# Two-group lead for the experts across loop boundaries, a routing table partly on GpSimd, and a combination shared by three engines

## The chip, the cores and the metric

The kernel runs on one core of one Trainium2 chip. The core has a matrix engine (TensorE, PE in the profile, with its weight loads as PEld), VectorE (DVE), ScalarE (ACT), GpSimd (POOL) and a queue engine (SyncE, SP), and 16 DMA engines that move data between the chip's memory (HBM) and the on-chip memory (SBUF). PE writes to a small accumulator memory, PSUM. The metric is the device time of one execution in microseconds.

## The reference, cut to what matters

The program is two layers of a perceiver over x, 16 batches of 64 tokens of 256 features (1024 tokens in all). Each layer is a cross attention to a context of 1601 tokens per batch, a self attention and a feed-forward block. All but the last block is untouched here. That last block is a mixture of 64 experts, of which each token takes 6, and each expert takes at most 64 tokens, in the order of the tokens:

```
scores = softmax(xf @ gate_w.T); topk_w, topk_idx = top_k(scores, 6)
pos    = rank of a (token, expert) pair among the pairs of its expert     # pairs with pos >= 64 are dropped
buf_tok[e, pos], buf_w[e, pos] = token, weight                            # 64 experts x 64 slots
gx  = xp[buf_tok]                                                         # rows of the normed tokens
hid = silu(gx @ W_gate[e]) * (gx @ W_up[e])                               # 96 wide
eo  = (hid @ W_down[e]) * buf_w
out = x + scatter_add(eo by token) + shared expert(xf)
```

## The kernel before, in words

The program is one function with one block of straight code and loops for each engine; the engines meet only through semaphores, and the order of the work on each engine is the order in which its block is written. Nothing is scheduled by a tool. The chip's memory holds a buffer `xn_dram` with the normed tokens and a buffer `y_dram` with a row for each pair of token and choice (`expert_rows` in the trace).

**Routing** (PE lines 1026 to 1065, DVE 1845 to 1902). PE computes the logits, DVE the softmax, the eight best experts of each token (`best1`, `at1`) and the one-hot rows `hot1` (line 1864; 8 token tiles x 6 choices x 64 experts = 3072 elements per partition). DVE then counts the chosen experts (`chosen`, line 1867, a reduction over the 6 choices), multiplies the shared expert's halves (line 1876, four times), and fills two more columns of the table `routed`: the one-hot row times the token's row (line 1878) and times the pair's number (line 1879). PE ranks the pairs with a triangular matrix (`pos`, line 1045). DVE turns ranks into one-hots over slots (`at_slot`, lines 1884 to 1887), and PE multiplies those with `routed` to get for each slot the token and the pair (`inverse`, line 1053). Six small DVE operations turn that into gather and scatter indices, and `slots_ready` releases POOL.

**Expert loop.** 64 experts run in 16 groups (NG) of 4 (EG). Buffers for weights, gathered rows and outputs are rings of 4 (RING), and the loops of PE, ACT, DVE and SP are `Fori` loops of 4 turns with 4 groups in each. For each group:

- POOL (`take_rows`, line 2044) gathers the group's 256 rows in two indirect DMAs (line 2048) and later scatters its outputs in two more (line 2061).
- PE transposes the rows (`slots_to_features`, line 1078), makes gate and up (`gate_up`, line 1090) and the down projection (`down`, line 1102).
- ACT copies the transposed rows out of PSUM (line 1334), applies the silu (line 1340) and copies the outputs into the ring `eo` (line 1346). DVE multiplies gate and up (line 1909).
- SP loads the weights of group n+4 once `gate_up` and `down` of group n are done (lines 2139 and 2142).

Inside a loop turn PE works one group ahead: the transposes of r+1, `gate_up` of r, `down` of r-1. The turn ends with `down` of the fourth group, and the next turn begins with the transposes of its first group, so nothing is ahead across that boundary. POOL's block is written out for all groups. After four gathers it goes, for each n, through: the scatter of group n (it waits for ACT's copy, `eo_ready`), the gather of group n+4 (it waits until PE has transposed group n, `gxT_filled`), and then a wait for the scatter of n-1 to land, upon which ACT may use that output buffer again (`eo_free`).

**Combination.** When all scatters have landed, SP loads `y_dram` by token tile into 4 buffers `yb` (line 2164; loads 4 to 7 wait for DVE), and DVE adds each tile's 6 rows, weighted, to x (line 1919, six operations per tile, each waiting for the one before). SP stores each finished tile (line 2167).

## Time and profile before

| what | value |
|---|---|
| median of 3 runs | 2175.77 us (2175.01 to 2177.19) |
| the profiled execution, its own time | 2168.67 us |
| its span, first to last instruction | 2166.9 us |
| busy share of the span | PE 88%, DVE 62%, ACT 36%, POOL 36% |
| mean granted clock of PE | 0.923 |
| the stage that the change touches | from 1978 us to the end |

How to read it: times in the profile count from the first instruction. A row of a timeline gives start, length, engine, line, operation, what it writes and reads, and in brackets how long the engine was idle before it and what ended that. A PE matmul's length is modelled, since matmuls overlap. "Granted clock" is the share of full speed that PE was allowed. For an indirect DMA, POOL's row is the time in which POOL makes the transfer, not the transfer; "to landing" is from issue to the arrival of its semaphore. Line numbers are those of the kernel before.

### The profile page before, as it was taken

How to read it: one execution, taken by the hardware profiler on the slowest of the kernel's cores; microseconds unless marked ns; L12 is line 12 of the kernel's file. 1: busy time of each engine (PE TensorE's matmuls, PEld its weight loads, DVE VectorE, ACT ScalarE, POOL GpSimd, SP SyncE). 2: the span in 40 equal slices, each digit the busy share in tenths (PEclk: the TensorE clock that was granted, in tenths of full speed). 3: DMA queues.
4: the chain of work that ended last, by engine and by line, in shares of the span. 5: the costliest groups of instructions: out<-in, count | busy, mean ns of one | idle time of the engine just before them, and what ended most of it. 6: DMA issues, size and time to landing. Idle time of an engine off the chain costs nothing.

```text
span 2166.9 us, 37407 instructions
## 1 busy us (share of the span) xinstructions
PE 1915.0 (88%) x12774; PEld 1418.8 (65%) x12886; DVE 1340.1 (62%) x2518; ACT 782.2 (36%) x1411; POOL 776.1 (36%) x544
## 2 busy tenths in 40 slices
PE   5999999999999999999999999866797699995872
PEld 3677777777777777777777777643534467773762
DVE  5676776776776776776667766658614655557104
ACT  3444444444444454454454454302210132221120
POOL 3435535445444544544454454216001000000461
PEclk9999999999999999999999999888898889997776
DMA  7011110111110110011111110110002000003574
GB/s 279 21 42 30 50 41 30 50 41 30 50 41 30 36 54 30 30 50 34 37 40 40 41 39 2 57 34 1 1 0 97 1 1 1 1 1 107 160 236 155
DMA packets 50617, 109.48 MB, mean 51 GB/s; under 512 B 8546, under 2 KB 24251, under 8 KB 49933
## 3 DMA queue, kind: packets, MB, share of 16 engines
q1 hardware_dynamic: 47500, 100.63, 14.2%
q0 software_dynamic: 3072, 8.26, 1.2%
q8 instruction: 28, 0.46, 0.1%
q14 instruction: 17, 0.13, 0.0%
HBM read 96.42 MB, written 12.58 MB: 50 GB/s over the span
## 4 chain that ended last, share of the span: by engine, by line
PE 71%; DVE 13%; issue 8%; ACT 3%; POOL 2%; DMA 2%; DVEq 0%; ACTq 0%; POOLq 0%; SPq 0%
PE psum L667 9%; PE psum L691 8%; PE psum L571 6%; PE psum L572 6%; PE psum L573 6%; PE psum L532 5%; PE psum L685 4%; PE psum L615 4%; PE psum L662 3%; PE psum L948 3%; DVE arena L1450 2%; PE psum L878 2%; PE psum L1090 2%; DVE keys_parts L1489 2%; POOL arena L2032 2%
## 5 line engine op out<-in xcount | busy, mean ns | idle before, releaser
L2018 POOL TENSOR_TENSOR arena<-arena 128x1024 f32<-128x1024 f32 x144 | 347.8, 2415 | 165.3 <-ACT arena L1197 164.7
L1450 DVE TENSOR_REDUCE arena<-psum 128x1 f32<-128x512 f32 x400 | 270.2, 687 | 152.6 <-PE psum L615 146.7
L667 PE MATMUL psum<-q_hi,keys_parts 128*128 128x256 f32 (+1 forms) x832 | 291.1, 374 | 0.0
L1197 ACT ACTIVATE arena<-psum 128x512 f32<-128x512 f32 (+1 forms) x416 | 240.4, 595 | 127.4 <-PE psum L667 102.2
L1184 ACT ACTIVATE arena<-arena 128x256 f32<-128x256 f32 (+1 forms) x209 | 87.3, 418 | 524.5 <-DVE arena L1507 524.5
L691 PE MATMUL psum<-arena 128*128 128x256 f32 (+1 forms) x832 | 235.2, 405 | 0.0
L667 PE MATMUL psum<-q_lo,keys_parts 128*128 128x256 f32 (+1 forms) x832 | 213.0, 278 | 0.0
L2007 POOL TENSOR_TENSOR arena<-arena 128x256 f32<-128x256 f32 (+1 forms) x176 | 130.0, 739 | 198.9 <-DVE arena L1512 198.6
L615 PE MATMUL psum<-keys_parts,q_max 128*128 128x512 f32 (+1 forms) x528 | 198.2, 406 | 3.0 <-DVE arena L1450 2.6
L1489 DVE TENSOR_TENSOR keys_parts<-arena,keys_parts 64x512 fp32r<-64x512 f32 (+1 forms) x272 | 155.2, 570 | 67.7 <-ACT keys_parts L1147 63.6
L571 PE MATMUL psum<-w_hi,ctx_hi 128*128 128x512 f32 (+1 forms) x418 | 187.2, 448 | 3.0 <-ACT keys_parts L1147 3.0
L1934 POOL TENSOR_TENSOR rstd<-vareps,minus_half 128x8 f32<-128x8 f32 x6 | 9.9, 1646 | 464.4 <-DVE vareps L1370 464.4
L572 PE MATMUL psum<-w_lo,ctx_hi 128*128 128x512 f32 (+1 forms) x418 | 175.0, 419 | 0.0
L691 PEld LDWEIGHTS psum<-arena 128*128 128x128 f32 (+1 forms) x832 | 140.9, 189 | 52.0 <-issue 41.2
L573 PE MATMUL psum<-w_hi,ctx_lo 128*128 128x512 f32 (+1 forms) x418 | 172.5, 413 | 0.0
L667 PEld LDWEIGHTS psum<-q_lo,keys_parts 128*128 128x128 f32 (+1 forms) x832 | 153.8, 185 | 12.4
L1147 ACT ACTIVATE keys_parts<-psum,cols 64x512 fp32r<-64x512 f32 (+1 forms) x272 | 158.9, 584 | 1.7
L667 PEld LDWEIGHTS psum<-q_hi,keys_parts 128*128 128x128 f32 (+1 forms) x832 | 157.6, 189 | 2.2
L1419 DVE TENSOR_TENSOR ctx_lo<-arena,ctx_hi 128x1024 fp32r<-128x1024 f32 x68 | 137.6, 2026 | 20.4 <-ACT ctx_hi L1133 20.4
L685 PE MATMUL psum<-arena 128*32 128x128 f32 (+1 forms) x3328 | 134.0, 279 | 0.0
L1507 DVE TENSOR_SCALAR arena<-psum 128x256 f32<-128x256 f32 (+1 forms) x209 | 87.5, 419 | 67.1 <-PE psum L691 45.5
L571 PE MATMUL psum<-ctx_hi,w_hi 128*128 128x512 f32 (+1 forms) x272 | 108.6, 399 | 22.4 <-DVE arena L1512 14.8
(283 smaller groups left out, 3508.2 us busy)
## 6 DMA issues: line engine op xcount, KB each, us to landing
arena<-in_ctxT SPq DMA_DIRECT2D x48, 512.0 KB, 4.4
arena<-in_ctx SPq DMA_DIRECT2D x48, 512.0 KB, 3.6
arena<-in_w_gu SPq DMA_DIRECT2D x16, 768.0 KB, 6.6
expert_rows<-zeros SPq DMA_DIRECT2D x8, 768.0 KB, 9.3
arena<-in_w_dn SPq DMA_DIRECT2D x16, 384.0 KB, 6.0
arena<-expert_rows SPq DMA_DIRECT2D x8, 768.0 KB, 5.5
arena<-in_w_q SPq DMA_DIRECT2D x1, 2048.0 KB, 8.1
arena<-in_w_o SPq DMA_DIRECT2D x1, 2048.0 KB, 14.6
```

Of the source, the lines that this page charges most:

```text
L571: nc.tensor.matmul(dst, sh, mh, start=(k == 0), stop=False)
L572: nc.tensor.matmul(dst, sh, ml, start=False, stop=False)
L573: mm = nc.tensor.matmul(dst, sl, mh, start=False, stop=(k == KC - 1))
L615: mm = nc.tensor.matmul(bank[:, r * n:(r + 1) * n], q_max[:, g, 2 * j:2 * j + 2, :].rearrange("p h q -> p (h q)"), keys_parts[:, g, 512 * ...
L667: mm = nc.tensor.matmul(sbank[0:n, c, g * 4 * S:(g + 1) * 4 * S], keys_parts[:, 2 * c + g, t * P:t * P + n], part[:, 2 * c + g].rearrange( ...
L685: nc.tensor.matmul(obank[32 * j:32 * j + 32, at:at + P], Vt[t % 2][0:n, (4 * c + j) * 32:(4 * c + j + 1) * 32], PT[t % 2][0:n, c, j * P:(j ...
L691: mm = nc.tensor.matmul(gbank[:, c * D:(c + 1) * D], ctxt[0:n, t, c * P:(c + 1) * P], fk[t % 2][0:n, :], start=(t == 0 and c == 0), stop=( ...
L1147: ins = nc.scalar.activation(keys_parts[half, 2 * c + u, at], kbank[q][c][half, 0:n], ACT.Identity, bias=bias[half])
L1197: nc.scalar.activation(PT[t % 2][0:n, c], sbank[0:n, c], ACT.Exp).then_inc(s["exp_done"], 1)
L1450: ins = nc.vector.tensor_reduce(maxq[:, u:u + 1, q], bank[:, 0:n], AX, ALU.max)
L1489: ins = nc.vector.tensor_tensor(keys_parts[there, 2 * c + u, at], k_full[c][here, 0:n], keys_parts[here, 2 * c + u, at].bitcast(F32), ALU. ...
L2018: nc.gpsimd.tensor_tensor(accP[0:n], accP[0:n], PT[t % 2][0:n], ALU.add).then_inc(s["acc_done"], 1)
```

## The change

Five things change. (1) PE and ACT work two groups ahead, across the loop's boundaries: a prologue transposes groups 0 and 1 and does `gate_up` of 0, a loop of 3 turns does for each group i the transposes of i+2, `gate_up` of i+1 and `down` of i, and the last four groups are written out behind it. DVE's and SP's loops stay. (2) POOL gathers five groups before its first scatter, and then for each n gathers n+5 before it scatters n; an output buffer is freed when the scatter of n-2 has landed, at the end of turn n. (3) The two products of the table `routed` move from DVE to POOL, behind a semaphore `hot_ready`; PE waits for them (`routed_ready`) before `inverse`. (4) The reduction that counts chosen experts becomes three additions. (5) The combination has 8 buffers; tiles 1, 4 and 6 are weighted by ACT and summed by POOL, the other five stay with DVE.

```diff
@@ buffers
-        yb = [Carve(at_temporary)([P, K1, D])] + [carve([P, K1, D]) for _ in range(3)]
+        hot_sums = kv_sum[:].rearrange("p c b e -> p (c b e)")[:, 0:NT * E1 * 3 // 2].bitcast(BF16).rearrange("p (i k e) -> p i k e", k=3, e=E1)
+        yb = [carve([P, K1, D]) for _ in range(4)]
+        carve = Carve(at_temporary)
+        yb += [carve([P, K1, D]) for _ in range(4)]
+        BY_POOL = (1, 4, 6)
@@ PE
             pe.wait_ge(onehots_ready, 1)
+            pe.wait_ge(routed_ready, 2)
...
-            with pe.Fori(0, NG // RING) as it:
-                slots_to_features(0)
-                for r in range(RING):
-                    if r + 1 < RING:
-                        slots_to_features(r + 1)
-                    gate_up(r)
-                    if r >= 1:
-                        down(r - 1)
-                down(RING - 1)
+            slots_to_features(0, 0)
+            slots_to_features(0, 1)
+            gate_up(0, 0)
+            with pe.Fori(0, NG // RING - 1) as it:
+                for i in range(RING):
+                    slots_to_features(it, i + 2)
+                    gate_up(it, i + 1)
+                    down(it, i)
+            for i in range(RING):
+                if i + 2 < RING:
+                    slots_to_features(NG // RING - 1, i + 2)
+                if i + 1 < RING:
+                    gate_up(NG // RING - 1, i + 1)
+                down(NG // RING - 1, i)
@@ ACT, behind the same loop
+            for i in BY_POOL:
+                act.wait_ge(y_loaded[i], 16)
+                for k in range(K1):
+                    nc.scalar.activation(yb[i][:, k], yb[i][:, k], ACT.Identity, scale=best1[:, i, k:k + 1]).then_inc(y_weighted, 1)
@@ DVE
-                nc.vector.tensor_reduce(chosen, hot1.rearrange("p i k e -> p i e k"), AX, ALU.add).then_inc(chosen_ready, 1)
+            dve.sem_inc(hot_ready, 1)
+            link(nc.vector.tensor_tensor(hot_sums, hot1[:, :, 0:3, :], hot1[:, :, 3:6, :], ALU.add))
+            link(nc.vector.tensor_tensor(chosen, hot_sums[:, :, 0, :], hot_sums[:, :, 1, :], ALU.add))
+            nc.vector.tensor_tensor(chosen, chosen, hot_sums[:, :, 2, :], ALU.add).then_inc(chosen_ready, 1)
...
-            nc.vector.tensor_scalar(routed[:, :, 1, :], routed[:, :, 0, :], rowid[:], None, ALU.mult)
-            last = vsteps.mark(nc.vector.tensor_tensor(routed[:, :, 2, :], routed[:, :, 0, :],
-                                                       pairid[:].rearrange("p i k -> p (i k)").unsqueeze(2).to_broadcast([P, NT * K1, E1]), ALU.mult))
...
-            for i in range(NT):
+            for i in [i for i in range(NT) if i not in BY_POOL]:
@@ POOL
+            pool.wait_ge(hot_ready, 1)
+            nc.gpsimd.tensor_tensor(routed[:, :, 1, :], routed[:, :, 0, :], rowid[:].unsqueeze(1).to_broadcast([P, NT * K1, E1]),
+                                    ALU.mult).then_inc(routed_ready, 1)
+            nc.gpsimd.tensor_tensor(routed[:, :, 2, :], routed[:, :, 0, :],
+                                    pairid[:].rearrange("p i k -> p (i k)").unsqueeze(2).to_broadcast([P, NT * K1, E1]),
+                                    ALU.mult).then_inc(routed_ready, 1)
...
+            pool.wait_ge(gxT_filled, 1)
+            take_rows(RING)
             for n in range(NG):
+                if n + 1 + RING < NG:
+                    pool.wait_ge(gxT_filled, n + 2)
+                    take_rows(n + 1 + RING)
                 pool.wait_ge(eo_ready, n + 1 + 2)
...
-                if n + RING < NG:
-                    pool.wait_ge(gxT_filled, n + 1)
-                    take_rows(n + RING)
-                if n >= 1:
-                    pool.wait_ge(eo_stored[(n - 1) % RING], 32 * ((n - 1) // RING + 1))
+                if n >= 2:
+                    pool.wait_ge(eo_stored[(n - 2) % RING], 32 * ((n - 2) // RING + 1))
                     pool.sem_inc(eo_free, 1)
+
+            done = 0
+            for i in BY_POOL:
+                pool.wait_ge(y_weighted, K1 * (BY_POOL.index(i) + 1))
+                for part, other in ((yb[i][:, 0:3], yb[i][:, 3:6]), (yb[i][:, 0], yb[i][:, 1]), (yb[i][:, 0], yb[i][:, 2]),
+                                    (x[:, i, :], yb[i][:, 0])):
+                    if done:
+                        pool.wait_ge(combined_pool, done)
+                    nc.gpsimd.tensor_tensor(part, part, other, ALU.add).then_inc(combined_pool, 1)
+                    done += 1
@@ SP
-                if i >= 4:
-                    sp.wait_ge(combined, K1 * (i - 3))
-                sp.dma_start(yb[i % 4], y_of_tile[i][0:K1].rearrange("k p d -> p k d")).then_inc(y_loaded[i % 4], 16)
+                sp.dma_start(yb[i], y_of_tile[i][0:K1].rearrange("k p d -> p k d")).then_inc(y_loaded[i], 16)
```

The order on the engines at three places, first before, then with the change (whose line numbers are its own). In the rows, `arena` is the large SBUF buffer from which most tiles are carved, `kv_sum` and `yT` are buffers used again for temporaries, `iota` holds 0 to 63.

DVE in the routing, from the one-hot rows to the slot one-hots, before:

```order
L1864 TENSOR_TENSOR arena<-iota,arena 128x48x64
L1867 TENSOR_REDUCE yT<-arena 128x512
L1876 TENSOR_TENSOR arena<-psum,arena 96x512 x4
L1878 TENSOR_SCALAR arena<-arena,rowid 128x48x64
L1879 TENSOR_TENSOR arena<-arena,pairid 128x48x64
L1884 TENSOR_TENSOR kv_sum<-arena,psum 128x3072
L1886 TENSOR_REDUCE arena<-kv_sum 128x48
L1887 TENSOR_TENSOR arena<-iota,arena 128x3072
```

and with the change:

```order
L1887 TENSOR_TENSOR arena<-iota,arena 128x48x64
L1890 TENSOR_TENSOR kv_sum<-arena 128x1536
L1891 TENSOR_TENSOR yT<-kv_sum 128x512
L1892 TENSOR_TENSOR yT<-yT,kv_sum 128x512
L1901 TENSOR_TENSOR arena<-psum,arena 96x512 x4
L1906 TENSOR_TENSOR kv_sum<-arena,psum 128x3072
L1908 TENSOR_REDUCE arena<-kv_sum 128x48
L1909 TENSOR_TENSOR arena<-iota,arena 128x3072
```

The reduction is replaced by three additions, of 1536, 512 and 512 elements, and the two products with `rowid` and `pairid` are gone from between the shared expert's products and the ranks.

POOL from the last rstd on, before (a piece; the pattern of two scatters and two gathers repeats until the last eight scatters):

```order
L1934 TENSOR_TENSOR rstd<-vareps,minus_half 128x8 x2
L2048 DMA arena<-normed_rows,arena 128x256 x8
L2061 DMA expert_rows<-arena 16384x256 x2
L2048 DMA arena<-normed_rows,arena 128x256 x2
L2061 DMA expert_rows<-arena 16384x256 x2
L2048 DMA arena<-normed_rows,arena 128x256 x2
L2061 DMA expert_rows<-arena 16384x256 x2
```

and with the change:

```order
L1954 TENSOR_TENSOR rstd<-vareps,minus_half 128x8 x2
L2073 TENSOR_TENSOR arena<-arena,rowid 128x48x64
L2075 TENSOR_TENSOR arena<-arena,pairid 128x48x64
L2068 DMA arena<-normed_rows,arena 128x256 x12
L2092 DMA expert_rows<-arena 16384x256 x2
L2068 DMA arena<-normed_rows,arena 128x256 x2
L2092 DMA expert_rows<-arena 16384x256 x2
L2068 DMA arena<-normed_rows,arena 128x256 x2
L2092 DMA expert_rows<-arena 16384x256 x2
```

POOL has the two products ahead of its gathers; 12 gathers instead of 8 come before the first scatter; each later pair of gathers stands ahead of a pair of scatters, and 12 scatters are last.

PE's loop over the experts, before (one turn, without the register rows):

```order
L1078 MATMUL psum<-ident,arena 128x128 x4
L1078 MATMUL psum<-ident,arena 128x128 x4
L1090 MATMUL psum<-arena 96x64 x16
L1078 MATMUL psum<-ident,arena 128x128 x4
L1090 MATMUL psum<-arena 96x64 x16
L1102 MATMUL psum<-arena 64x256 x4
L1078 MATMUL psum<-ident,arena 128x128 x4
L1090 MATMUL psum<-arena 96x64 x16
L1102 MATMUL psum<-arena 64x256 x4
L1090 MATMUL psum<-arena 96x64 x16
L1102 MATMUL psum<-arena 64x256 x8
```

and with the change (prologue and one turn's first two groups):

```order
L1086 MATMUL psum<-ident,arena 128x128 x8
L1098 MATMUL psum<-arena 96x64 x16
L1117 UNCONDITIONAL_BRANCH
L1086 MATMUL psum<-ident,arena 128x128 x4
L1098 MATMUL psum<-arena 96x64 x16
L1110 MATMUL psum<-arena 64x256 x4
L1086 MATMUL psum<-ident,arena 128x128 x4
L1098 MATMUL psum<-arena 96x64 x16
L1110 MATMUL psum<-arena 64x256 x4
```

Each step of the turn now begins with the transposes of two groups on, and `down` (64x256) follows in every step, the first of a turn too.

## Rows read from the trace of the kernel before

**Rows 1.** Windows by stage: us; busy PE, PEld, DVE, ACT, POOL; clock; DMA; GB/s

```profile
1971.50:2004.00 32.50, 15.09 (x69) 6.09 (x67) 31.24 (x41) 4.29 (x6) 0.00 (x0) 0.77 0.12 39
...
2017.30:2133.60 116.30, 85.80 (x704) 75.24 (x704) 6.72 (x16) 24.81 (x48) 60.05 (x59) 0.76 0.58 189
```

**Rows 2.** Timeline of DVE in the routing: start us, us, engine, line, operation

```profile
1981.88 5.39 DVE L1867 TENSOR_REDUCE yT<-arena 128x512 bf16<-128x3072 bf16 x1
1987.19 2.47 DVE L1876 TENSOR_TENSOR arena<-psum,arena 96x512 f32<-96x512 f32 x4
...
1990.51 3.35 DVE L1879 TENSOR_TENSOR arena<-arena,pairid 128x3072 bf16<-128x3072 bf16 x1
1993.78 3.34 DVE L1884 TENSOR_TENSOR kv_sum<-arena,psum 128x3072 f32<-128x3072 bf16 x1
...
2000.54 3.36 DVE L1887 TENSOR_TENSOR arena<-iota,arena 128x3072 bf16<-128x3072 f32 x1
```

**Rows 3.** Timeline of POOL in the loop, and of SP's queue at its end

```profile
2010.78 1.28 POOL L2048 DMA_INDIRECT arena<-normed_rows,arena  x1 [48.49 <-DVEq L1901]
...
2030.74 1.02 POOL L2061 DMA_INDIRECT expert_rows<-arena  x1 [9.56 <-ACT arena L1346]
...
2033.37 1.05 POOL L2048 DMA_INDIRECT arena<-normed_rows,arena  x1 [0.30 <-issue]
...
2038.68 1.04 POOL L2048 DMA_INDIRECT arena<-normed_rows,arena  x1 [0.30 <-issue]
...
2133.63 11.61 SPq L2164 DMA_DIRECT2D arena<-expert_rows  x6
```

**Rows 4.** Groups by line, 2017:2134: busy us, mean ns, idle before, releaser

```profile
L1078 PE MATMUL psum<-ident,arena 128*128 128x128 f32 x64 | 14.4, 366 | 25.2 <-DMA arena<-normed_rows,arena 23.1 <-issue 1.4 <-ACT arena L1334 0.7
```

**Rows 5.** Timeline of PE in the loop's second turn

```profile
2048.55 5.27 PE L1090 MATMUL psum<-arena 128*96 128x64 f32 x32
...
2059.56 0.66 PE L1078 MATMUL psum<-ident,arena 128*128 128x128 f32 x4
2060.05 2.85 PE L1090 MATMUL psum<-arena 128*96 128x64 f32 x32
2062.84 1.08 PE L1102 MATMUL psum<-arena 96*64 96x256 f32 x8
```

**Rows 6.** DMA, 2010:2134: queues; then landings of lines 2048, 2061

```profile
q1 hardware_dynamic: 3072, 14.16, 34.9%
q0 software_dynamic: 3072, 8.26, 21.1%
...
DMA to landing us min/median/max: 2.7/3.7/8.6
...
DMA to landing us min/median/max: 2.4/4.3/7.5
```

**Rows 7.** Groups by line and form of POOL, the whole span

```profile
L2037 POOL TENSOR_TENSOR arena<-k_sum,blockmask 128x4096 f32<-128x4096 f32 x1 | 7.0, 7029 | 0.0
...
L2018 POOL TENSOR_TENSOR arena<-arena 128x1024 f32<-128x1024 f32 x128 | 304.7, 2381 | 155.0 <-ACT arena L1197 154.4
L2007 POOL TENSOR_TENSOR arena<-arena 128x256 f32<-128x256 f32 x160 | 118.4, 740 | 192.7 <-DVE arena L1512 192.4
```

**Rows 8.** Timelines of DVE and POOL, an earlier stretch where both work

```profile
1467.92 4.41 DVE L1627 TENSOR_TENSOR arena<-arena 128x4096 fp8e4<-128x4096 f32 x1
1472.36 5.16 DVE L1628 TENSOR_TENSOR arena<-arena,halfmask 128x4096 f32<-128x4096 fp8e4 x1
...
1463.88 4.10 POOL L2032 TENSOR_TENSOR arena<-arena,blockmask 128x512 f32<-128x512 f32 x4 [40.20 <-DVE arena L1621]
1471.06 9.41 POOL L2032 TENSOR_TENSOR arena<-arena,blockmask 128x512 f32<-128x512 f32 x4 [3.08 <-PE psum L813]
```

**Rows 9.** Timeline of DVE in the combination, first and last of 8 tiles

```profile
2138.44 3.09 DVE L1919 SCALAR_TENSOR_TENSOR x<-arena,x 128x256 f32<-128x256 f32 x6 [12.74 <-DMA arena<-expert_rows]
...
2161.66 3.09 DVE L1919 SCALAR_TENSOR_TENSOR x<-arena,x 128x256 f32<-128x256 f32 x6 [0.23 <-DVE x L1919]
```

More of the change, by code:

```diff
@@ L284, in perceiver @@
         eo_free = sem("eo_free")
-        y_loaded = [sem(f"y_loaded{r}") for r in range(4)]
+        y_loaded = [sem(f"y_loaded{i}") for i in range(NT)]
+        y_weighted = sem("y_weighted")
+        combined_pool = sem("combined_pool")
         combined = sem("combined")
-        finished = sem("finished")
         carve = Carve(SPLIT_WORDS)
@@ new lines, in slots_to_features, with gate_up @@
+            def slots_to_features(it, i):
+                n, r, turn = RING * it + i, i % RING, it + i // RING
+                pe.wait_ge(gx_loaded[r], 32 * (turn + 1))
+                pe.wait_ge(gxT_ready, n + 1)
+                for c in range(KC):
+                    for a in range(EG // 2):
+                        mm = nc.tensor.transpose(psum[:, r % 2, (c * 2 + a) * P:(c * 2 + a + 1) * P], gx[r][:, a, c * P:(c + 1) * P], ident[:])
+                mm.then_inc(gxT_filled, 1)
+            def gate_up(it, i):
+                n, r, turn = RING * it + i, i % RING, it + i // RING
+                pe.wait_ge(gu_loaded[r], 16 * (turn + 1))
+                pe.wait_ge(gxT_ready, n + 1 + 2)
+                pe.wait_ge(hid_ready, n + 1)
+                bank = psum[0:I1, 2 + r % 2]
+                for u in range(2):
+                    for e in range(EG):
+                        for k in range(KC):
+                            mm = nc.tensor.matmul(bank[:, (u * EG + e) * CAP:(u * EG + e + 1) * CAP], w_gu[r][:, k, e, u * I1:(u + 1) * I1],
+                                                  gxT[r % 2][:, k, e * CAP:(e + 1) * CAP], start=(u == 0 and e == 0 and k == 0),
+                                                  stop=(k == KC - 1), skip_group_check=True)
+                mm.then_inc(gu_filled, 1)
@@ new lines, in down @@
+            def down(it, i):
+                n, r, turn = RING * it + i, i % RING, it + i // RING
+                pe.wait_ge(dn_loaded[r], 16 * (turn + 1))
+                pe.wait_ge(hid_ready, n + 1 + 2)
+                pe.wait_ge(eo_ready, n + 1)
+                for e in range(EG):
+                    u = CAP * (e % 2)
+                    mm = nc.tensor.matmul(psum[u:u + CAP, 4 + r % 2, (e // 2) * D:(e // 2 + 1) * D], hid1[r % 2][:, e * CAP:(e + 1) * CAP],
+                                          w_dn[r][:, e, :], start=(e < 2), stop=True, skip_group_check=True, tile_position=(0, u))
+                mm.then_inc(down_filled, 1)
@@ new lines, in outputs_landing @@
+            def outputs_landing(it, i):
+                n, r = RING * it + i, i % RING
+                act.wait_ge(down_filled, n + 1 + 2)
+                act.wait_ge(eo_free, n + 1)
+                nc.scalar.copy(eo[r].rearrange("p a d -> p (a d)"), psum[:, 4 + r % 2]).then_inc(eo_ready, 1)
+            slots_landing(0, 0)
+            slots_landing(0, 1)
+            silu_gate(0, 0)
+            with act.Fori(0, NG // RING - 1) as it:
+                for i in range(RING):
+                    slots_landing(it, i + 2)
+                    silu_gate(it, i + 1)
+                    outputs_landing(it, i)
```

86 lines of the change are left out of this document (26 added, 60 removed).

## The prediction

> **What bounds the kernel now.** I read the busy time by stage first, then the timeline of each stage that the change touches, then the DMA figures, and last an older stretch in which VectorE (DVE) and GpSimd (POOL) work side by side. All of the change lies behind 1978 us. The rows by stage show different bounds there [rows 1]: until 2004 us DVE is busy for 31.24 of 32.50 us, so the routing is DVE's; in the expert loop no engine is full (TensorE, PE, 85.80 of 116.30 us at a mean granted clock of 0.76, POOL 60.05), so its bound is waits; the combination behind it is DVE alone.
>
> Routing: from the count of chosen experts at 1981.88 us to the end of the slot one-hots at 2003.90 DVE runs without a gap [rows 2], 22.0 us, and PE's next step needs that end.
>
> Loop: it takes 122.85 us from the first gather's issue (2010.78) to SP's first load of expert rows (2133.63) [rows 3]. POOL issues a gather or scatter every 1.33 us (2033.37 to 2038.68 is four), but its first scatter comes 19.96 us after its first gather [rows 3]. PE loses 23.1 us in six waits for gathered rows, two at each of three loop boundaries [rows 4]. Behind such a wait its clock is at the lower of its two levels: 32 gate and up matmuls take 5.27 us at 2048.55 against 2.85 at 2060.05 [rows 5]. The work from 2048.55 to 2059.56 (two gate-up steps, one set of transposes, one down step) took 11.0 us, where full-clock rows make 2.85 + 0.66 + 2.85 + 1.08 = 7.4 [rows 5]: 3.6 us lost to the clock behind each boundary.
>
> So the loop's 122.85 us are: 6.5 until PE's first transposes (an estimate: two issues and a gather's landing of 3.7 to 4 us), 16 groups of about 4.5 us (0.66 + 2.85 + 1.08, less overlaps [rows 5]) = 72, 23.1 waiting, 3 x 3.6 = 11 of low clock, and a remainder of 10.2 for the start's low clock and the last group's landing and scatters.
>
> DMA: in this stretch the weights' queue kept the 16 engines busy for 34.9% of 124 us = 43.3 us, which is 3.6 for each of the 12 groups loaded in the loop, and POOL's queue for 21.1% = 26.2 us, or 1.6 per group [rows 6]. Gathers land after 3.7 us at the median and 8.6 at worst [rows 6].
>
> **The change, part by part.**
>
> *Expert loop.* No boundary drains PE any more, and by the first scatter POOL has issued 12 gathers instead of 8. So 52 issues follow: 19.96 + 52 x 1.33 = 89.1 us, and 2.4 until the last scatter has landed (the shortest landing [rows 6]): **91.5 us is POOL's floor**, 31 below today. PE's own sum without waits is 6.5 + 72 + 10.2 = 88.7, just under it. But the DMA engines have 3.6 + 1.6 = 5.2 us of work in each of the 12 turns with weights, and POOL's turn is 5.3: a late transfer can hardly be caught up, and gathers will often land nearer to the 8.6 us that the worst take today than to 3.7. The deeper prefetch covers most of that: the gather of group m+2 is issued three POOL turns (16 us) before the scatter of group m. I let one boundary's worth of waiting (23.1 / 3 = 7.7 us) survive, scattered: 99 us, a **gain of 24 us**. The ends: 31 if no gather is late; 12 if two boundaries' worth and one stretch at low clock survive (91.5 + 15.4 + 4 = 111).
>
> The added waits in the loop cost nothing by themselves. An output buffer is handed back one turn later, so ScalarE's (ACT) landing of group n waits until POOL is through turn n-2; POOL then has turn n-1, 5.3 us, before it wants that landing. Behind ACT's wait stand the next groups' copies and the silu; without that turn the loss would be PE's. Gathers now go ahead of scatters in POOL's order, 2.7 us in which the scatter would wait for ACT. SP's weight loads keep their order. The last four groups written out on PE and ACT add code, not work.
>
> *Routing.* DVE loses the 5.39 us reduction and the table's two products (1989.66 to 1993.78, 4.1 us) [rows 2], and gets three adds: 1536 elements at the rate of the 3072-element product at 1990.51 is 1.7 us, and 512 elements twice 0.6. Lower ends, should pure bfloat16 adds run at twice that rate: 0.9 and 0.4. POOL gets two products of 3072 elements. Nearest row: its 4096-element product with an operand broadcast, 7.03 us [rows 7], so 5.3 each; dense float32 operands cost (2381 - 740) / 768 = 2.14 ns per element [rows 7], so 6.8 as the upper end. If all ran side by side, the counts would be ready 2.9 us after 1981.88, the four shared-expert products (2.47) would follow, and the last three operations (1993.78 to 2003.90) take 10.1: one-hots at 1997.4, 6.5 us earlier, with POOL done by 1992.6 to 1995.5, hidden.
>
> But here DVE and POOL do not run side by side when both read two operands from SBUF. DVE's product at 1472.36 took 5.16 us where one of the same size took 4.41 [rows 8]: it waited until POOL's current product ended. POOL's four products from 1471.06 took 9.41 us where four earlier ones took 4.10 [rows 8]: one waited for the first DVE product, one for the second, and each time the waiting engine went first when the other stopped. The three new adds all read two SBUF operands. So the first add starts, POOL's first product takes its place in the gap behind it, the second add waits for that, POOL's second product comes next, and the third add waits again: counts at 1981.88 + 1.7 + 5.3 + 0.6 + 5.3 + 0.6 = 1995.4, + 2.5 + 10.1 = 2008.0: **a loss of 4 us**. The ends: 3 to 7 lost (0.9 + 5.3 + 0.4 + 5.3 + 0.4, or 1.7 + 6.8 + 0.7 + 6.8 + 0.7), or 6.5 gained without the exclusion. PE's new wait for POOL's table is met by then; behind it stand the shared down projection and the loop, which move with it.
>
> The Trainium skill (GPSIMD Engine Reference, Performance versus the Vector engine) puts a two-input tensor_tensor at about 2.6 cycles per element, which at its 1.2 GHz makes 6.7 us for each product, an estimate, and the loss 7 instead of 4. The broadcast row above, 1.72 ns per element, is below that rate.
>
> *Combination.* Today the first rows land 4.8 us after SP's issue, and DVE then needs 26.3 us for 8 tiles (2138.44 to 2164.75 [rows 9]), 31.1 in all. DVE keeps 5 tiles, 5 x 3.1 = 15.6 us; POOL adds 3 tiles, each one operation of 768 elements (0.74 + 512 x 2.14 ns = 1.83) and three of 256 (0.74) [rows 7] = 4.05, together 12.2. ACT's scalings lie under DVE's first tile. Both engines read two SBUF operands in all of these, so they alternate: 15.6 + 12.2 = 27.8, less about 0.13 at each of some 24 hand-overs (POOL's delayed product cost 0.91 us behind DVE's end, a free one 1.03 [rows 8]), 24.7; with the 4.8 and a little over half a us without data 30, against 31.1: **a gain of 1 us**. The ends: 3 lost if hand-overs save nothing and gaps add up; 6 gained if they run side by side (4.8, one DVE tile, ACT's six scalings at no more than POOL's 0.74 each, 12.2: 24.7). Issuing all eight loads at once gains nothing: DVE never waits behind the first.
>
> **Sum.** -24 + 4 - 1 = -21 us against the profiled execution of 2168.67 us (its span is 2166.9, the rest lies around it). The median of the runs, 2175.77, lies 7.1 higher; I subtract from the median: **2155 us**. A measurement of this kernel tells 0.2%, 4.4 us, from no change.
>
> **The rivals.**
> 1. *DVE and POOL do not block each other in these forms.* For it: the trace has only float32 and broadcast cases. Against: [rows 8]. Then -24 - 6.5 - 6 = -36: 2139 us.
> 2. *POOL's issue rate is the loop's only bound.* For it: two groups of lead and 16 us between gather and scatter. Against: 5.2 us of DMA work per 5.3 us turn, and the landing of 8.6. Then -31 + 4 - 1 = -28: 2148 us. The Trainium skill (DMA: Bandwidth & Descriptors, Queues, rings and completion order) says that a DMA engine switches between queues packet by packet; by that rule a gather would not stand behind whole weight loads, and this case would hold.
> 3. *The DMA engines become the bound*, with gathers late in most turns: loop 111, so -12 + 4 - 1 = -9: 2167 us.
> 4. *Slower: PE stays at the low clock.* It is granted behind waits [rows 5], and with POOL as the bound PE has a short wait in each turn instead of a long one in four. A group then takes 5.3 + 1.2 + 2.1 = 8.6 us (the last two just under double their full-clock rows), 16 of them 138, with 6.5 and about 8 some 152: 29 lost, in all +32: 2208 us. The total turns slower when the loop passes 120 us, that is at 6.6 us per group, with half of the groups at low clock. Against it: at low clock PE has no waits, and [rows 5] show the high level back one group later.
> 5. *The order is not what is claimed.* Excluded by the order of issues, which shows gathers ahead of scatters and PE two steps ahead across the loop's ends.
>
> **Numbers.** Forecast 0.43, rival 1 0.18, rival 2 0.19, rival 3 0.13, rival 4 0.06, and 0.01 for a total within 2 us of today. The forecast's own range is 2149 to 2162. The range of 8 in 10 takes in most of rivals 1 to 3: 2138 to 2168. Slower by over 0.2%: rival 4, 0.06. Within: 0.04, of which 0.03 is rival 3's upper end. Faster: the rest, 0.90.
>
> **What would show it.** Right: no wait for gathers at every fourth group and 5.5 to 6 us per group; POOL's issues at 1.33 us with few gaps; the second and third add each as long as a POOL product; one-hots later than today; DVE and POOL alternating in the combination. Wrong: adds of 0.6 us beside POOL's products (rival 1); low-clock matmuls through the loop (rival 4); most gathers landing after 8 us or more (rival 3).

## The result, and the profile after

The changed kernel took 2139.22 us (median of 4 executions, 2135.77 to 2147.40), the kernel before 2175.39 in the same comparison (4 executions, 2165.45 to 2177.19). The ratio is 0.9848, with a 95% interval of 0.9808 to 0.9889. Taken again later, the two were 2141.39 (6 executions) and 2168.25 (11): 0.9877, 0.9847 to 0.9908. So the medians differ by 36 us in the first comparison and by 27 in the later, larger one, where 21 were forecast. The time lies in the forecast's range of 2138 to 2168, 1.2 us above its lower end in the first comparison, and below the likeliest case's own range of 2149 to 2162.

The profiled execution of the changed kernel is the slowest of its four, 2147.40 us, 21.3 under the profiled one of before. Its stages (windows: us from start to end; length; busy PE, PEld, DVE, ACT, POOL; clock; DMA share; GB/s) answer to [rows 1]. They run from the end of `hot1` to the slot one-hots, from the first gather's issue to the first load of expert rows, and from there to the end:

```profile
1981.14:2006.26 25.12, 5.56 (x45) 2.95 (x43) 24.43 (x11) 0.59 (x1) 11.31 (x2) 0.64 0.00 0
...
2013.09:2114.18 101.09, 90.34 (x729) 76.69 (x727) 9.50 (x20) 24.61 (x48) 64.96 (x64) 0.82 0.69 222
2114.18:2145.70 31.52, 0.00 (x0) 0.00 (x0) 21.91 (x30) 7.51 (x18) 12.49 (x12) 0.50 0.72 233
```

The routing went from 22.0 us to 25.1, the loop from 122.85 to 101.1. DVE and POOL in the routing (their timelines), beside [rows 2]:

```profile
1977.78 3.36 DVE L1887 TENSOR_TENSOR arena<-iota,arena 128x3072 bf16<-128x3072 f32 x1
1981.29 6.11 DVE L1890 TENSOR_TENSOR kv_sum<-arena 128x1536 bf16<-128x1536 bf16 x1
1987.43 5.44 DVE L1891 TENSOR_TENSOR yT<-kv_sum 128x512 bf16<-128x512 bf16 x1
1992.91 0.42 DVE L1892 TENSOR_TENSOR yT<-yT,kv_sum 128x512 bf16<-128x512 bf16 x1
...
1981.28 5.31 POOL L2073 TENSOR_TENSOR arena<-arena,rowid 128x3072 bf16<-128x3072 bf16 x1 [19.69 <-DVEq L1889]
1986.54 6.05 POOL L2075 TENSOR_TENSOR arena<-arena,pairid 128x3072 bf16<-128x3072 bf16 x1
```

The first add and POOL's first product start together, and the add ends 0.8 us behind the product. The second add ends 0.3 us behind the second product, which is itself 0.7 us longer than the first. The third add, with POOL idle, takes 0.42 us. The two engines take turns, as the forecast had it, but POOL goes first: the first and the second add wait, where the forecast had the second and the third.

The loop (POOL's timeline, SP's first load, and the group of PE's transposes), beside [rows 3, 4]:

```profile
2013.09 1.28 POOL L2068 DMA_INDIRECT arena<-normed_rows,arena  x1 [20.50 <-DVEq L1923]
...
2029.43 1.03 POOL L2092 DMA_INDIRECT expert_rows<-arena  x1 [0.73 <-issue]
...
2042.68 1.05 POOL L2068 DMA_INDIRECT arena<-normed_rows,arena  x1 [0.30 <-issue]
...
2047.98 1.04 POOL L2068 DMA_INDIRECT arena<-normed_rows,arena  x1 [0.30 <-issue]
...
2082.13 1.03 POOL L2092 DMA_INDIRECT expert_rows<-arena  x1 [2.95 <-ACT arena L1359]
...
2114.18 12.35 SPq L2200 DMA_DIRECT2D arena<-expert_rows  x8
...
L1086 PE MATMUL psum<-ident,arena 128*128 128x128 f32 x64 | 12.7, 332 | 3.9 <-DMA arena<-normed_rows,arena 2.8 <-issue 1.1
```

POOL issues without a gap, a turn in 5.30 us (2042.68 to 2047.98), until 2071 us; after that it waits for ACT (2.95 us ahead of a scatter). PE's six long waits at the boundaries are gone: 2.8 us are left of 23.1. POOL's waits from there on go with a lower clock (PE's timeline, beside [rows 5]):

```profile
2051.28 2.85 PE L1098 MATMUL psum<-arena 128*96 128x64 f32 x32
...
2056.57 1.11 PE L1086 MATMUL psum<-ident,arena 128*128 128x128 f32 x4 [1.43 <-DMA arena<-normed_rows,arena]
2057.48 5.28 PE L1098 MATMUL psum<-arena 128*96 128x64 f32 x32
...
2081.54 5.28 PE L1098 MATMUL psum<-arena 128*96 128x64 f32 x32
...
2089.56 3.37 PE L1098 MATMUL psum<-arena 128*96 128x64 f32 x32
```

Behind a wait of 1.43 us four groups ran at the lower of the clock's two levels (1.2 of 2.4 GHz), 8.0 us apart (2057.48 to 2089.56 is four), with no wait between them; the high level came back within the next gate and up (3.37 us). A group of 8.0 us is 2.7 longer than POOL's turn of 5.30, close to POOL's waits of 2.6 to 3.0 us.

The combination (DVE, then POOL's first tile), beside [rows 9]:

```profile
2119.00 3.09 DVE L1941 SCALAR_TENSOR_TENSOR x<-arena,x 128x256 f32<-128x256 f32 x6 [12.74 <-DMA arena<-expert_rows]
2123.52 20.03 DVE L1941 SCALAR_TENSOR_TENSOR x<-arena,x 128x256 f32<-128x256 f32 x24 [1.43 <-DMA arena<-expert_rows]
...
2123.84 3.54 POOL L2106 TENSOR_TENSOR arena<-arena 128x768 f32<-128x768 f32 x3 [11.18 <-ACT arena L1378]
2127.47 0.78 POOL L2106 TENSOR_TENSOR x<-x,arena 128x256 f32<-128x256 f32 x1
```

From SP's issue at 2114.18 to DVE's end at 2143.55 are 29.4 us, 31.1 before. DVE's last four tiles took 20.03 us where four alone take 4 x 3.1 = 12.4: 7.6 us more, in which it waited beside POOL's adds.

### The profile page after: what moved, and what is told of

It reads as the page before. It is cut to its first block, busy times and chain, and to the rows that moved or that the text cites. A ratio compares the mean times of both kernels' runs of the same rounds, so it can differ in the third digit from the quotient of the medians.

```text
span 2145.7 us, 37402 instructions
## 1 busy us (share of the span) xinstructions
PE 1913.4 (89%) x12774; PEld 1416.0 (66%) x12886; DVE 1340.2 (62%) x2500; ACT 788.9 (37%) x1429; POOL 799.5 (37%) x558
## 4 chain that ended last, share of the span: by engine, by line
PE 72%; DVE 13%; issue 8%; ACT 3%; POOL 2%; DMA 1%; DVEq 0%; SPq 0%; ACTq 0%; POOLq 0%
PE psum L675 9%; PE psum L699 8%; PE psum L579 6%; PE psum L580 6%; PE psum L581 6%; PE psum L540 5%; PE psum L693 4%; PE psum L623 4%; PE psum L670 3%; PE psum L956 3%; DVE arena L1473 2%; PE psum L1098 2%; PE psum L886 2%; DVE keys_parts L1512 2%; POOL arena L2052 2%
```

## The experiments

Each is the changed kernel or the kernel before with one edit or two. Medians of before in the same comparisons were 2168.25 us (for `as_changed`, `products_late`, `loop_alone` and `spare_transposes`), 2169.57 (`pool_alone`, `engines_alone`, `half_weights` and `late_and_weighted`) and 2169.31 (`adds_alone`, `engines_and_spare` and `pool_longer`). Rows carry the line numbers of their own kernel.

**The same kernel again (`as_changed`).**

> The changed kernel itself, for a second profile and more executions. Its first profiled execution took 2147.4 us, 21.3 less than the profiled one of before, as forecast; the median of its executions is 36 us less. Theory: the difference between its executions is the stretch from 2056 to 2091 us, four expert groups of 8.0 us at the low clock where full clock and POOL's issues make 5.3 (4 x 2.7 = 11 us); the shorter executions have no such stretch. Expect executions from 2135 to 2148, and in a profile of a short one a loop (first gather's issue to the first load of expert rows) of 90 to 94 us without a turn of 8 us. Rival: executions differ in the 1978 us ahead of the routing; then a short profile shows the loop at 101 us again and its stages ahead of 1978 us shorter by 8 to 12 us.

Its executions took 2140.27 to 2145.98 us. The new profile is of one of 2140.68, and its loop took 92.14 us (window row, then POOL's timeline, and the landings of its gathers):

```profile
2015.34:2107.48 92.14, 74.90 (x729) 63.48 (x727) 9.50 (x20) 24.64 (x48) 64.95 (x64) 0.98 0.78 244
...
2015.34 1.28 POOL L2068 DMA_INDIRECT arena<-normed_rows,arena  x1 [20.49 <-DVEq L1923]
...
2031.79 1.03 POOL L2092 DMA_INDIRECT expert_rows<-arena  x1 [0.84 <-ACT arena L1359]
...
2083.51 1.01 POOL L2068 DMA_INDIRECT arena<-normed_rows,arena  x1 [0.31 <-issue]
2084.82 1.03 POOL L2092 DMA_INDIRECT expert_rows<-arena  x1 [0.30 <-issue]
...
2097.23 0.98 POOL L2092 DMA_INDIRECT expert_rows<-arena  x1 [3.33 <-ACT arena L1359]
...
2104.97 0.99 POOL L2092 DMA_INDIRECT expert_rows<-arena  x1 [0.30 <-issue]
...
DMA to landing us min/median/max: 2.8/7.2/8.3
```

The clock is at 0.98, and no turn takes 8 us. The loop is 8.95 us shorter than in the first profile; `hot1` ended 2.26 us later; the difference, 6.7, is that of the two times. So the loop's difference goes with the stretch at the low level, and the 2 us ahead of the routing are another matter, which stays open: among the profiles here `hot1` ends up to 4.2 us apart, ahead of any edit. PE waited for gathers in nearly every turn, 9.1 us in ten waits, and POOL did not wait between the first scatter and the last gather: 20 gathers and 20 scatters at 1.33 us. Only behind the last gather did POOL wait, about 6 us in three waits beyond its 0.30 at each issue.

**POOL's products behind the adds (`products_late`).** Edit to the changed kernel:

```diff
-            dve.sem_inc(hot_ready, 1)
-            pool.wait_ge(hot_ready, 1)
+            pool.wait_ge(chosen_ready, 1)
```

> The changed kernel with POOL's two table products started behind DVE's last add, not beside the first. Theory (an operation of DVE with two SBUF operands and a POOL operation shut each other out): the adds cost 1.6 us (0.8 + 0.3 + 0.4, what was left of them after the waits), and from the third add's end the one-hots need 12.9 us as before, if the products and the last three operations of DVE get along (one of them reads PSUM, one has a single operand); the third, with two SBUF operands, can be held by up to 2.4 us. So one-hots 14.5 to 17 us behind the end of hot1, not 25.1: 8 to 10.5 us less than the changed kernel in the mean. Rival 1: the adds are slow by themselves (6.1 and 5.4 us): no gain. Rival 2: POOL's products hold any DVE operation: the four shared-expert products and the rest are stretched by up to 11 us, gain 0 to 3.

```profile
1979.22 0.96 DVE L1888 TENSOR_TENSOR kv_sum<-arena 128x1536 bf16<-128x1536 bf16 x1
1980.21 0.43 DVE L1889 TENSOR_TENSOR yT<-kv_sum 128x512 bf16<-128x512 bf16 x1
...
1983.71 3.35 DVE L1904 TENSOR_TENSOR kv_sum<-arena,psum 128x3072 f32<-128x3072 bf16 x1 [0.23 <-PE psum L1052]
1987.10 3.35 DVE L1906 TENSOR_REDUCE arena<-kv_sum 128x48 f32<-128x3072 f32 x1
1990.49 4.50 DVE L1907 TENSOR_TENSOR arena<-iota,arena 128x3072 bf16<-128x3072 f32 x1
...
1981.17 5.31 POOL L2071 TENSOR_TENSOR arena<-arena,rowid 128x3072 bf16<-128x3072 bf16 x1 [21.55 <-DVE yT L1890]
1986.44 5.34 POOL L2073 TENSOR_TENSOR arena<-arena,pairid 128x3072 bf16<-128x3072 bf16 x1
```

DVE's and POOL's timelines settle it. The adds take 0.96 and 0.43 us where they took 6.11 and 5.44. Beside POOL's products DVE's product with a PSUM operand and its reduction keep their 3.35 us; the last one, with two SBUF operands, takes 4.50 instead of 3.36 and ends 3.2 us behind POOL's product. The routing took 15.8 us, and the kernel 2129.01, 12.4 under the changed one. Of these the routing explains 9.3, the loop 1.4 in the profiles (90.79 us); the other 1.7 are not accounted for, but `hot1` ended 4.2 us earlier in this profile than in that of `as_changed`. The Trainium skill (SBUF — State Buffer, SBUF: two separate sides) says that DVE with two SBUF inputs and a GpSimd operation that reads SBUF hold a shared port pair exclusively. These rows agree on which operations wait. In the same section the Trainium skill has the pair held for the whole instruction. In the combination DVE's operations took 0.48 us alone and up to 1.98 beside POOL's, and their 7.6 us of waiting stand against 13.2 us of POOL's adds (three tiles of 3.54 + 0.09 + 0.78); so, as the profile times them, parts of the operations do overlap.

**Three adds, nothing on POOL (`adds_alone`).** The kernel before, the products left on DVE:

```diff
-                nc.vector.tensor_reduce(chosen, hot1.rearrange("p i k e -> p i e k"), AX, ALU.add).then_inc(chosen_ready, 1)
+            link(nc.vector.tensor_tensor(hot_sums, hot1[:, :, 0:3, :], hot1[:, :, 3:6, :], ALU.add))
+            link(nc.vector.tensor_tensor(chosen, hot_sums[:, :, 0, :], hot_sums[:, :, 1, :], ALU.add))
+            nc.vector.tensor_tensor(chosen, chosen, hot_sums[:, :, 2, :], ALU.add).then_inc(chosen_ready, 1)
```

> The kernel before with the three adds in place of the reduction alone; the table's two products stay on DVE behind the shared-expert products. Theory: the adds cost 1.85 us in all (0.96 + 0.43 + 0.42, as without POOL beside them) in place of 5.39, so the routing takes 18.5 us from the end of hot1 to the one-hots instead of 22.05: 3.5 us are the adds' own, and of the 9.3 that moving the products behind them gave, POOL's part is 18.5 - 15.8 = 2.7. Rival (the adds need POOL's edit, or cost more where the products follow them): 20 to 22.

The routing took 18.54 us, the kernel 2164.63 (ratio 0.9975, 0.9955 to 0.9995). So the adds gained 3.5 us; putting the products on POOL gains 2.7 more behind the adds, and loses 6.6 beside them (25.1 against 18.5). The rival, adds that cost more where DVE's own products follow them, would have made 20 to 22 us.

**The loop alone (`loop_alone`).** The kernel before with the change's order of the expert loop on PE, ACT and POOL, on PE for instance:

```diff
-            with pe.Fori(0, NG // RING) as it:
...
+            slots_to_features(0, 0)
+            slots_to_features(0, 1)
+            gate_up(0, 0)
+            with pe.Fori(0, NG // RING - 1) as it:
+                for i in range(RING):
+                    slots_to_features(it, i + 2)
+                    gate_up(it, i + 1)
+                    down(it, i)
...
```

> The kernel before with the new order of the expert loop alone (PE, ACT and POOL), routing and combination as before. Theory: the loop takes 101 us where it has a low-clock stretch and 90 to 94 where it has none, against 122.85: a median 28 to 32 us under before, profile 22 to 32 under. The forecast's own loop of 99 us in every execution would make it 24. Rival: POOL's and DVE's edits elsewhere bring a part of the gain (later gathers, other phase of the clock): under 20.

2136.43 us, 31.8 under before, and its loop took 91.9 us, at a clock of 0.98; all six executions lie within 2135.43 to 2137.50. It is 5.0 us faster than the changed kernel. The routing's loss less the combination's gain makes 1.4 of that; in the two profiles `hot1` ended 2.7 us earlier here, ahead of any edit, which was not explained.

**POOL alone, PE and ACT alone (`pool_alone`, `engines_alone`).** The first has only this part of the loop's change, the second all of it but this:

```diff
+            pool.wait_ge(gxT_filled, 1)
+            take_rows(RING)
             for n in range(NG):
+                if n + 1 + RING < NG:
+                    pool.wait_ge(gxT_filled, n + 2)
+                    take_rows(n + 1 + RING)
                 pool.wait_ge(eo_ready, n + 1 + 2)
...
-                if n + RING < NG:
-                    pool.wait_ge(gxT_filled, n + 1)
-                    take_rows(n + RING)
-                if n >= 1:
-                    pool.wait_ge(eo_stored[(n - 1) % RING], 32 * ((n - 1) // RING + 1))
+                if n >= 2:
+                    pool.wait_ge(eo_stored[(n - 2) % RING], 32 * ((n - 2) // RING + 1))
                     pool.sem_inc(eo_free, 1)
```

> The kernel before with POOL's new order alone (gathers one group further ahead, in front of the scatters, buffers freed one turn later); PE and ACT still finish four groups before they begin the next. Theory: PE's 4.3 us per group against POOL's 5.3 leaves 4 us per four groups, which covers a drained boundary (2 to 3 us): loop 92 to 97 us, nearly the whole gain of the loop, a median 26 to 31 us under before. Rival: the drain and the clock behind it remain, and POOL waits at each boundary for the transposes that follow it: loop 103 to 115, 8 to 20 under.

2144.68 us (ratio 0.9869, 0.9825 to 0.9913), 24.9 under before, where 26 to 31 were expected. The profiled loop took 99.93 us, between the 92 to 97 of the theory and the rival's 103 to 115 (window row, then PE's timeline):

```profile
2010.42:2110.35 99.93, 87.64 (x728) 73.72 (x726) 9.45 (x20) 24.69 (x48) 64.95 (x64) 0.85 0.71 225
...
2060.36 1.11 PE L1078 MATMUL psum<-ident,arena 128*128 128x128 f32 x4 [1.92 <-DMA arena<-normed_rows,arena]
```

The clock was at 0.85: three groups ran at the low level behind a drained boundary and this wait. One of four executions, 2136.29, is as fast as those of the loop alone. So POOL's order brings most of the gain. That the order of PE and ACT adds its 8 us by taking away such drains fits the two profiles, but was not tested by itself.

> The kernel before with the new order of the expert groups on PE and ACT alone; POOL still gathers group n+4 behind the scatter of group n and frees output buffers as before. Theory (POOL's gather ahead of the scatter is what the loop needed): the gather of group m+4 then stands behind scatter m, and PE needs its rows before it can finish group m+2, so two groups take landing 4 + transposes 0.7 + gate and up 2.85 + product 0.8 + down 1.1 + landing 0.7 + scatter and gather 5.3 = 15 us, 7.5 per group: loop 110 to 125 us against 122.85, within 10 us of before either way. Rival (the drained boundaries on PE were what cost): loop 92 to 100, a median 23 to 31 under before.

2188.56 us, slower than before (ratio 1.0090, 1.0059 to 1.0122). The loop took 142.6 us, longer than either theory gave (PE's timeline, POOL's, window row):

```profile
2038.14 1.11 PE L1077 MATMUL psum<-ident,arena 128*128 128x128 f32 x4 [8.34 <-DMA arena<-normed_rows,arena]
...
2063.90 5.28 PE L1089 MATMUL psum<-arena 128*96 128x64 f32 x32
...
2071.72 1.12 PE L1077 MATMUL psum<-ident,arena 128*128 128x128 f32 x4 [0.64 <-DMA arena<-normed_rows,arena]
2072.63 5.27 PE L1089 MATMUL psum<-arena 128*96 128x64 f32 x32
...
2072.51 1.02 POOL L2071 DMA_INDIRECT expert_rows<-arena  x1 [3.36 <-ACT arena L1350]
...
2009.46:2152.07 142.61, 123.40 (x728) 103.28 (x726) 9.44 (x20) 24.75 (x48) 65.43 (x64) 0.58 0.48 158
```

PE, now asking for rows two groups ahead that POOL gathers behind a scatter, waited 8.34 us; its clock fell and did not rise again in the loop (0.58 in the mean). A group took 8.0 to 8.7 us, and POOL waited for ACT in each. The forecast's fourth rival, a kernel slower because PE stays at the low clock, is what this half of the change does alone: 19 us slower, where that rival had 32.

**What keeps the clock low (`engines_and_spare`, `spare_transposes`).** Six spare transposes per group ahead of a group's own, in PE's loop, added to `engines_alone`:

```diff
+            def spare():
+                for c in range(6):
+                    nc.tensor.transpose(psum[:, 7, c % 4 * P:(c % 4 + 1) * P], ident[:], ident[:])
...
+                    spare()
                     slots_to_features(it, i + 2)
```

> The kernel engines_alone (PE and ACT in the new order, POOL in the old; loop 142.6 us, all but its first 24 us at the low clock with PE waiting 0.3 to 0.6 us in most groups) with six spare transposes of a constant per group on PE in front of the group's transposes. Theory (short waits that return in every group are what keeps the clock low): the spare work fills them, the clock comes back as it does elsewhere after 10 to 35 us without a wait, and a group takes 7.5 us or less at the high level: loop 115 to 130. Rival (the waits have nothing to do with it): groups stay at the low level and get 1.75 us longer: loop 160 to 166.

2185.17 us, against 2188.56 without them. The clock did come back (0.75 in the mean, matmuls of 2.85 us again), but the loop took 138.75 us and not 115 to 130: a faster PE waited 1 to 2.4 us for the next gather, and behind the longer of these waits its clock fell again. The theory holds for the clock and fails for the time. The same edit to the changed kernel:

> The changed kernel with six more PE transposes of a constant, into a free PSUM bank, ahead of each group's transposes in the loop (12 times; nobody reads them). Theory: the clock falls behind PE's waits for gathers, and POOL's turn of 5.3 us is the bound, so 0.9 us of added PE work per group lies in the waits at no cost and keeps the high level: loop 90 to 94 us in every execution, a median at or up to 3 us under the changed kernel's, and none near 2147. Rival 1: PE is the bound in most turns (4.3 us of its own plus waits that overlap less than thought): 12 x 0.9 = 11 us slower. Rival 2: the low clock has nothing to do with the waits: a turn at the low level then takes 8.0 + 1.7, and executions with such a stretch are 7 us longer than 2147.

2138.26 us against 2141.39 for the changed kernel, one execution at 2144.39. That one was profiled: the high level held from 2012 to 2090 us, then fell behind a late gather:

```profile
2089.12 0.66 PE L1086 MATMUL psum<-ident,arena 128*128 128x128 f32 x4 [1.74 <-DMA arena<-normed_rows,arena]
2089.62 4.62 PE L1098 MATMUL psum<-arena 128*96 128x64 f32 x32
```

The loop took 98.3 us. So the added PE work costs nothing, which speaks against PE as the bound, and it does not keep the clock up in every execution.

**POOL or the DMA engines (`pool_longer`, `half_weights`).** A longer turn of POOL in the changed kernel:

```diff
+                nc.gpsimd.tensor_tensor(spare[:, n], ident[:].unsqueeze(1).to_broadcast([P, 2, P]), ident[:].unsqueeze(1).to_broadcast([P, 2, P]),
+                                        ALU.mult)
                 if n >= 2:
```

> The changed kernel with one more POOL operation in each of the 16 turns of its loop (a product of 256 elements into memory that nobody reads, 0.74 to 0.79 us). Theory (POOL's issues are the loop's bound): 13 turns get 0.8 longer, 6.1 instead of 5.3; the last three lie in the end, where PE is late: loop 102 to 103 at the high clock, 10 to 11 us more. PE then waits 1.8 us a turn; if that holds its clock down for longer, turns take 8.0 and more and the loop lies between 105 and 140 (the condition of the rival that came out slower). Rival (PE or the DMA engines are the bound): 92 to 95.

With a product of 0.63 us in each turn POOL's turns got 0.54 us longer, as they should where POOL's issues are the bound, and the loop took 108.9 us, with stretches at the low level from about 2041.6 and 2082.5 us. The median was 2155.06 (10 executions from 2141.62 to 2163.92), 14 above the changed kernel's. POOL's added time alone is 13 x 0.54 = 7 us; the fastest execution lies 5.9 above the changed kernel's fastest of 2135.77. The rest goes with the low clock, which this run does not separate.

Less work for the DMA engines in the changed kernel; half of each group's weights are not loaded anew, so its outputs are wrong:

```diff
-                    load_gu(it + 1, r)
+                    sp.dma_start(w_gu[r][:, 0:1], d["w_gu1"][RING * (it + 1) + r, :, 0:1]).then_inc(gu_loaded[r], 16)
...
-                    load_dn(it + 1, r)
+                    sp.dma_start(w_dn[r][:, 0:EG // 2], d["w_dn1"][RING * (it + 1) + r, :, 0:EG // 2]).then_inc(dn_loaded[r], 16)
```

> The changed kernel whose loop reloads only half of each group's weights (12 loads of 384 KB and 12 of 192 KB in place of 768 and 384; the other half stays that of the group four earlier, so the outputs differ). Theory (POOL's issues, 1.33 us each, are the loop's only bound): POOL's turns stay at 5.3 us and the loop at 90 to 92; only the end, where PE waits for the last gather, gets up to 3 us shorter as gathers land after 4 and not 7 us: 0 to 4 us under the changed kernel. Rival (the 5.2 us of DMA work per turn are as much a bound): turns of 4.3 to 4.9, 7 us or more under.

2135.56 us. The loop took 86.9 us. The landings of its gathers and its last POOL rows:

```profile
DMA to landing us min/median/max: 2.8/3.4/3.9
...
2031.64 1.02 POOL L2092 DMA_INDIRECT expert_rows<-arena  x1 [0.72 <-issue]
...
2083.37 1.01 POOL L2068 DMA_INDIRECT arena<-normed_rows,arena  x1 [0.31 <-DMA expert_rows<-arena]
2084.68 1.03 POOL L2092 DMA_INDIRECT expert_rows<-arena  x1 [0.30 <-issue]
...
2095.85 0.98 POOL L2092 DMA_INDIRECT expert_rows<-arena  x1 [1.09 <-ACT arena L1359]
...
2099.71 0.99 POOL L2092 DMA_INDIRECT expert_rows<-arena  x1 [0.30 <-issue]
```

From the first gather's issue to the last one's there are 68.1 us, and 68.2 with whole weights: the DMA engines are no bound of the turns. All of the 5.2 us by which the loop got shorter came behind the last gather, which was more than the 3 allowed for: from the next scatter to SP's load 17.5 us (2084.68 to 2102.23), and 22.7 with whole weights (2084.82 to 2107.48).

**A faster version (`late_and_weighted`).** `products_late` with ACT weighting tiles 1, 3, 5 and 6 and DVE adding up their rows; POOL takes no part in the combination:

```diff
-        BY_POOL = (1, 4, 6)
+        WEIGHTED = (1, 3, 5, 6)
+        IN_ORDER = (0, 2, 1, 3, 4, 5, 6, 7)
...
+                if i in WEIGHTED:
+                    dve.wait_ge(y_weighted, K1 * (WEIGHTED.index(i) + 1))
+                    for part, other in ((yb[i][:, 0:3], yb[i][:, 3:6]), (yb[i][:, 0], yb[i][:, 1]), (yb[i][:, 0], yb[i][:, 2]),
+                                        (x[:, i, :], yb[i][:, 0])):
...
+                        nc.vector.tensor_tensor(part, part, other, ALU.add).then_inc(combined, 1)
```

> The changed kernel with POOL's products behind the adds, as in products_late, and with POOL left out of the combination: ACT weighs four of the eight tiles and DVE adds their rows up (one add of 768 elements and three of 256, some 1.9 us a tile instead of 3.1). Theory (POOL's adds only take turns with DVE's): DVE needs 4 x 3.1 + 4 x 1.9 = 20 us and waits 1.5 us for the third tile: from the first load to the last operation 26 to 27 us instead of 29.4, so 2.5 to 3.5 us under products_late. Rival 1: ACT's and DVE's work hold each other up too (both in SBUF): 29 to 31. Rival 2: the loads are the bound (2.26 us each, 8 of them behind 4.8): no less than 24.

2127.30 us (ratio to before 0.9809, 0.9777 to 0.9841), faster than the changed kernel and than before. From the first load to DVE's last operation 28.6 us passed, 0.9 less than in `products_late`, not 2.5 to 3.5. The kernel's 1.7 us under `products_late` come from two comparisons and are not clear of noise. The unweighted tiles keep their 3.09 us beside ACT, but a weighted tile takes DVE 2.45 us and not 1.9 (1.88 for the first three adds, 0.42 for the last, and gaps):

```profile
2105.76 1.88 DVE L1940 TENSOR_TENSOR arena<-arena 128x768 f32<-128x768 f32 x3
2107.68 0.42 DVE L1940 TENSOR_TENSOR x<-x,arena 128x256 f32<-128x256 f32 x1
2108.21 1.88 DVE L1940 TENSOR_TENSOR arena<-arena 128x768 f32<-128x768 f32 x3
```

## Why the prediction was right, and where it was wrong

**Loop: the mechanism right, the size not.** POOL's issues are the bound of the turns, as its floor of 91.5 us supposed: 92.1 and 91.9 us were measured where the clock stayed high. The step that failed is "I let one boundary's worth of waiting (23.1 / 3 = 7.7 us) survive, scattered". Gathers did land late, 7.2 us at the median. But PE's waits for them (9.1 us) lie under POOL's turns and cannot be added to its floor; half the weights halved the landing and left the turns as they were. A gain of 31, not 24: rival 2's loop is the one that came. The Trainium skill (DMA: Bandwidth & Descriptors, Queues, rings and completion order) has the engines switch between queues packet by packet; landings of 7.2 us with the whole weights and 3.4 with half show that gathers and loads share the engines, not how. That the floor itself was met to 0.6 us is in part luck, as two of its parts were off and nearly cancelled: the first scatter came 16.45 us after the first gather, not 19.96, and the twelve scatters behind the last gather took 22.7 us to SP's load, not 12 x 1.33 + 2.4 = 18.4. So lateness did cost some 5 us, as half the weights show, but at the end alone and not scattered. With a stretch at the low level, as in the first profile, the loop takes 101 us, and the forecast's 99 is then near, by another cause than the one given.

**Routing: the cause right, the order not.** 3.1 us were lost, against 4, with ends of 3 to 7. POOL's first product went ahead of the first add and not behind it; since two adds of the three wait either way, the sum is much the same. The adds run at twice the rate of the product (0.96 us for 1536 elements), which is the lower end. `products_late` shows the exclusion as the cause, so rival 1 falls; that its 2139 us is the time measured is a coincidence. POOL's products took 5.31 us, as estimated from the broadcast row. The estimate of 6.7 us from the Trainium skill's 2.6 cycles per element (GPSIMD Engine Reference, Performance versus the Vector engine) was above the 5.31 measured.

**Combination: right.** 1.75 us gained against 1. DVE's last operation came 24.55 us after its first began, with 1.43 us of waiting for data: 23.1 us of the two engines' turns, where 24.7 were supposed. Hand-overs saved more.

**The sum.** Loop -30.7, routing +3.1, combination -1.75: -29.4 against the profiled execution of 2168.67, or 2139.3 us, close to the medians of 2139.22 and 2141.39. The base was off too: the three executions of 2175 to 2177 us are near the upper end of before (medians of 2168 to 2170 in the later, larger samples). Both errors, the base some 7 us too high and the gain some 8 too small, raised the forecast: from 2169 its -21 would have been 2148, still 7 to 9 us above. So 2155 is 14 to 16 us above the two medians, and the time stayed in the range only just.

**Rivals.** Rival 3 (the DMA engines) falls by `half_weights`. Rival 4 had its mechanism right and its condition wrong: a short wait in each turn did not hold the clock down for long in the changed kernel (ten waits of 0.5 to 1.4 us at 0.98 of full speed), while POOL's old order under PE's new one did. What decides between the two levels no run here shows.

## What to carry to other kernels

When an engine's issue rate bounds a loop, as POOL's 1.33 us per issue did here, the waits of the other engines lie under it; price lateness only where that engine itself has to wait, here behind the last gather. Before two operations are put side by side on VectorE and GpSimd, count their SBUF operands: here operations with two of them waited beside GpSimd's (0.96 us became 6.11), and those that read PSUM or reduced did not, so GpSimd's share gained 2.7 us beside these and lost 6.6 beside the adds. A lead on the consumers alone can be worse than none (2188.56 us against 2169.57); it needs the producer's order to move with it.

## What had not been expected of the hardware

The same wait gave different clocks: PE waited 1.43 us at 2055 us in the first profile and fell for 34 us of unbroken work, and 1.40 us at the same place in the second profile and stayed at the high level. In `engines_alone` waits of 0.3 to 0.6 us between groups went with a low clock for the remaining 114 us of the loop. POOL kept its 1.33 us per gather or scatter with half the weights and with all (68.1 and 68.2 us for the same issues).
